# One transpose for two token stacks, a bias folded by transfers, and a later x split

## The edit

The stacks of a batch's two tiles lie side by side in `s_tok` (64 columns each) and are transposed together; each tile then has its own 64 rows of `c_st`, and the other tile's rows of `stack` are zero. `bsum` is folded from 128 rows to 8 by four rounds of a transfer (upper half of the rows to the lower partitions) and a VectorE addition; the 8 rows are split and stored into `c_st` for both tiles, and meet 16 columns of ones. In every batch the routing of the second tile stands behind the first sum of outputs (`c12`), and the split of the next batch's x is reordered; in the first batch all of it comes behind the exponentials and the first copies. The loads of `c_st` double from three to six per batch.

```diff
+BROWS = 8
+HALF_ROWS = LC_ROWS + 2 * BROWS
+STACK = TPB * HALF_ROWS
...
+            def move_rows(n):
+                rows = P >> (n + 1)
+                if n:
+                    sp.wait_ge(s_fold, n)
+                sp.dma_start(folding[0:rows, :], bsum[rows:2 * rows, :]).then_inc(s_moved, 16)
...
+            move_rows(0)
             sp.wait_ge(s_free, NB * QP + NB)
+            load_c(lambda part: as_f32(p_hl[0:R, part, :]), tiles=(0,))
+            move_rows(1)
+            load_c(lambda part: as_f32(p_hl[0:R, part, :]), tiles=(1,))
+            move_rows(2)
...
+            move_rows(3)
+            sp.wait_ge(s_bparts, 2)
+            for h in range(TPB):
+                for part in (HI, LO):
+                    row = h * HALF_ROWS + LC_ROWS + part * BROWS
+                    sp.dma_start(as_f32(c_st[row:row + BROWS, :]), as_f32(p_hl[0:BROWS, part, :])).then_inc(s_brows, 16)
...
+            def copy_stacks(b):
+                act.wait_ge(s_tr, b + 1)
+                for h in range(TPB):
+                    act.activation(stack[rows_of_tile(h), h, :], ps[T_BANK][rows_of_tile(h), 0:P], ACT.Copy).then_inc(s_stack, 1)
...
                 weighted_high(t + 1)
                 copy_first_out(b, 1)
+                if b == 0:
+                    for quadrant in (A11, A21, A12, A22):
+                        x_high(1, quadrant)
...
+            def fold_bias_sums(n):
+                rows = P >> (n + 1)
+                dve.wait_ge(s_bacc, NB * 2 * KT)
+                dve.wait_ge(s_moved, 16 * (n + 1))
+                if n:
+                    dve.wait_ge(s_fold, n)
+                dve.tensor_tensor(bsum[0:rows, :], bsum[0:rows, :], folding[0:rows, :], ALU.add).then_inc(s_fold, 1)
...
                 routing(t)
-                routing(t + 1)
                 dve.wait_ge(s_p1, b + 1)
...
                 dve.tensor_tensor(c12, half_sums(B_BANK), c21, ALU.add).then_inc(s_u2, 1)
+                routing(t + 1, between=lambda: weighted_low(t))
                 if b == 0:
-                    weighted_low(t)
+                    weighted_low(t + 1)
                 if b < B - 1:
                     x_low(b + 1, 0, A11)
                     x_low(b + 1, 1, A21)
+                if b:
+                    weighted_low(t + 1)
+                if 0 < b < B - 1:
                     x_low(b + 1, 2, A12)
...
             for q in range(2, MT):
                 pe.wait_ge(s_clo, q - 1)
                 for b in range(NB):
                     row_tile_block(q, b)
-                    if q == MT - 1 and b == 0:
-                        pe.wait_ge(s_const, 1)
-                        pe.wait_ge(s_bparts, 2)
-                        bias_sums(0)
-                        bias_sums(1)
-                    if q == MT - 1 and b == 1:
-                        bias_sums(2)
...
+            def transpose_stacks(b):
+                pe.wait_ge(s_tlo, TPB * b + TPB)
+                pe.matmul(ps[T_BANK][:, 0:P], s_tok[:], ident[:], start=True, stop=True).then_inc(s_tr, 1)
...
+            def first_stack_products(b):
+                pe.wait_ge(s_stack, TPB * b + TPB)
+                pe.wait_ge(s_c, 16 * TPB * len(STACK_P) * (b + 1))
+                if b == 0:
+                    pe.wait_ge(s_brows, 16 * TPB * 2)
                 lo, hi = BLOCKS[0]
+                for h in range(TPB):
+                    stack_product(h, CONV_BANK[h], lo, hi, skip=R).then_inc(s_eg, 1)
...
                 first_block(t)
-                first_block(t + 1, between=[(2, lambda: transpose_stack(t)), (5, lambda: first_stack_product(t))])
+                first_block(t + 1)
...
-                product(b, P1, A_BANK, True, between=[(1, lambda: transpose_stack(t + 1)), (3, lambda: first_stack_product(t + 1))])
+                product(b, P1, A_BANK, True, between=[(1, lambda: transpose_stacks(b)), (3, lambda: first_stack_products(b))])
...
-                product(b, P2, A_BANK, False)
+                product(b, P2, A_BANK, False, between=[(3, lambda: transpose_weighted(t))])
+                if b:
+                    pe.wait_ge(s_side21, b)
+                product(b, P4, D_BANK, True)
                 stack_product(0, A_BANK, *half_cols[1], skip=SIDE)
...
-                product(b, P4, D_BANK, True, between=[(1, lambda: transpose_weighted(t))])
```

More of the change, by code:

```diff
@@ L62 @@
 LC_ROWS = len(STACK_P) * R
-ONE_ROWS = (64, 96)
-STACK = ONE_ROWS[-1] + 1
+BROWS = 8
+HALF_ROWS = LC_ROWS + 2 * BROWS
+STACK = TPB * HALF_ROWS
+assert STACK == P
 T_BANK, W_BANK = 6, 7
@@ L150, in adaln_ffn @@
         ident = sb("ident", [P, P], F32R)
-        s_tok = sb("s_tok", [P, STACK + 1], F32R)
+        s_tok = sb("s_tok", [P, STACK], F32R)
         stack = sb("stack", [STACK, 2, P], F32R)
@@ L170, in adaln_ffn, with rows_of_tile @@
         t1, b12, t2, t3, t4 = (tmp[:, n, :] for n in range(5))
+        folding = tmp[:].rearrange("p n w -> p (n w)")[:, 5 * HALF - W:5 * HALF]
+        def rows_of_tile(h):
+            return slice(h * HALF_ROWS, (h + 1) * HALF_ROWS)
         p_dram = nc.dram_tensor("p_dram", [2, P, W], F32).ap()
@@ L201, in adaln_ffn @@
         s_bparts = sem("bias_products_in_parts")
-        s_bias = sem("bias_summed")
-        s_bhi = sem("bias_high")
-        s_blo = sem("bias_ready")
+        s_moved = sem("bias_rows_moved")
+        s_fold = sem("bias_rows_folded")
+        s_brows = sem("bias_rows_ready")
         s_const = sem("constants_ready")
@@ L212, in adaln_ffn @@
         s_bzero = sem("bias_sums_cleared")
-        s_zero = sem("stack_and_c_preset")
+        s_zero = sem("stack_preset")
         s_as = sem("lora_a_slot_ready")
@@ L348, in load_x, with load_c @@
                              xT[TPB * b:TPB * b + TPB].rearrange("h p w -> p h w")).then_inc(s_x, 16)
-            def load_c(p_rows):
-                for n, part in enumerate(STACK_P):
-                    sp.dma_start(as_f32(c_st[n * R:(n + 1) * R, :]), p_rows(part)).then_inc(s_c, 16)
+            def load_c(p_rows, tiles=range(TPB)):
+                for h in tiles:
+                    for n, part in enumerate(STACK_P):
+                        row = h * HALF_ROWS + n * R
+                        sp.dma_start(as_f32(c_st[row:row + R, :]), p_rows(part)).then_inc(s_c, 16)
+            def move_rows(n):
[3 more added lines that the diff above has]
+                sp.dma_start(folding[0:rows, :], bsum[rows:2 * rows, :]).then_inc(s_moved, 16)
             spill_first(0)
@@ L368, in _ @@
             load_row_tile(6, rows_of(7))
-            sp.wait_ge(s_zero, 1)
+            sp.wait_ge(s_tg, 4 * (NJ - 1))
+            sp.wait_ge(s_bacc, NB * 2 * KT)
+            move_rows(0)
             sp.wait_ge(s_free, NB * QP + NB)
-            load_c(lambda part: as_f32(p_hl[0:R, part, :]))
-            for part in (HI, LO):
-                sp.dma_start(p_dram[part], as_f32(p_hl[:, part, :])).then_inc(s_pst, 16)
+            load_c(lambda part: as_f32(p_hl[0:R, part, :]), tiles=(0,))
+            move_rows(1)
+            load_c(lambda part: as_f32(p_hl[0:R, part, :]), tiles=(1,))
+            move_rows(2)
             sp.wait_ge(s_clo, 7)
@@ L444, in _ @@
             pool.wait_ge(s_ident, 1)
-            step(pool.memset(as_f32(c_st[LC_ROWS // 32 * 32:ONE_ROWS[0], :]), 0.0))
-            step(pool.memset(as_f32(s_tok[:]), 0.0))
-            pool.memset(as_f32(s_tok[:, ONE_ROWS[0]:STACK:ONE_ROWS[1] - ONE_ROWS[0]]), 1.0).then_inc(s_zero, 1)
+            step(pool.memset(as_f32(stack[:]), 0.0))
+            pool.memset(as_f32(s_tok[:]), 1.0).then_inc(s_zero, 1)
             def right_sum_parts(n, j, raw, operand):
@@ L497, in _ @@
             lora_a_slot(0)
[L499 to L504, removed]
             first_sum_parts(3)
@@ L578, in tile_high @@
                     operand_high(mt, 2, B22)
[L580 to L585, removed]
             def p_high(b):
@@ L599, in left_sum_high, with token_stack_high @@
                 split_high(act, s_hl[n][:, HI, :, :], quadrants[raw_of_s[n]]).then_inc(s_shi, 1)
+            def token_stack_high(t):
+                act.wait_ge(s_first, t + 1)
+                col = t % TPB * HALF_ROWS
+                src = ps[CONV_BANK[t % TPB]][:, 0:R].unsqueeze(1).to_broadcast([P, 2, R])
+                split_high(act, s_tok[:, col + R:col + 3 * R].rearrange("p (m r) -> p m r", r=R), src).then_inc(s_thi, 1)
             for h in range(2):
@@ L611, in _ @@
                 x_high(0, quadrant)
+            act.wait_ge(s_free, NB * QP + NB)
+            for part in (HI, LO):
+                act.dma_start(p_dram[part], as_f32(p_hl[:, part, :])).then_inc(s_pst, 16)
             tile_high(6)
@@ L614, in _ @@
             g_block_high(7)
-            bias_high(0)
-            bias_high(1)
+            act.wait_ge(s_fold, 4)
+            act.wait_ge(s_pst, 32)
+            act.wait_ge(s_c, 16 * TPB * len(STACK_P))
+            split_high(act, p_hl[0:BROWS, HI, :], bsum[0:BROWS, :]).then_inc(s_bparts, 1)
             operand_high(7, 1, B21)
-            bias_high(2)
```

(89 more changed lines are left out.)

## The computation

```python
def cond(x, weight, bias, lora_a, lora_b, scale, adapter_id):       # 8 adapters, rank 16
    base = einsum('bsi,oi->bso', x, weight) + bias
    low = einsum('bsi,bri->bsr', x, lora_a[adapter_id])
    return base + scale[adapter_id][:, None, None] * einsum('bsr,bor->bso', low, lora_b[adapter_id])

def ffn(x, gate_w, base_w, base_b, lora_A, lora_B):                 # 8 experts, rank 16, top 2
    weights, selected = top_k(einsum('bsd,ed->bse', x, gate_w), 2)
    weights = softmax(weights, axis=2)
    w_full = sum(one_hot(selected, 8) * weights[..., None], axis=2)
    low = einsum('bsd,erd->ebsr', x, lora_A)
    lora_out = einsum('ebsr,eor,bse->bso', low, lora_B, w_full)
    return einsum('bsd,od->bso', x, base_w) + base_b + 2.0 * lora_out

out = x + ffn(cond(x, ...), ...)    # x: (8, 256, 1024) float32; weights 1024 x 1024
```

## Baseline

| | |
|---|---|
| median of 3 runs | 346.72 us (346.2 to 347.21) |
| the profiled execution: time, span | 347.44 us, 345.6 us |
| busy: PE / DVE / ACT / POOL | 340.9 / 220.5 / 100.4 / 96.4 us |
| granted TensorE clock, mean | 0.999 |
| chain that ended last, by engine | PE 93%, DMA 3%, DVE 3% |
| chain, first lines of the kernel | L1080 37%, L1001 26%, L1033 12% |

### Profiler output for the unedited kernel

How to read it: one execution, slowest core, us unless ns; L and a number is a source line. 1 busy time by engine, 2 the same in 40 slices (tenths; PEclk the granted TensorE clock), 3 DMA queues, 4 the chain that set the end, 5 groups by cost and what they waited for, 6 DMA issues and landing times.

```text
span 345.6 us, 5151 instructions
## 1 busy us (share of the span) xinstructions
PE 340.9 (99%) x1896; PEld 312.2 (90%) x1896; DVE 220.5 (64%) x569; ACT 100.4 (29%) x230; POOL 96.4 (28%) x101
## 2 busy tenths in 40 slices
PE   8999999999999999999999999999999999999995
PEld 7999999999999998899899899899889889989984
DVE  4997898975964287638456555673763753845722
ACT  6563104042043231513312323321431331341110
POOL 3002603722958561500500410230050050050000
PEclk9999999999999999999999999999999999999999
DMA  8951488273161497160151043034035016012002
GB/s 253 288 193 62 159 309 264 96 281 141 61 189 38 157 419 305 61 206 4 61 138 73 30 126 114 3 117 154 1 112 158 0 69 202 1 62 88 0 31 93
DMA packets 20733, 44.21 MB, mean 128 GB/s; under 512 B 4579, under 2 KB 12003, under 8 KB 20452
## 3 DMA queue, kind: packets, MB, share of 16 engines
q1 hardware_dynamic: 20274, 43.72, 36.9%
q10 hardware_dynamic: 434, 0.16, 0.2%
HBM read 27.54 MB, written 16.64 MB: 128 GB/s over the span
## 4 chain that ended last, share of the span: by engine, by line
PE 93%; DMA 3%; DVE 3%; ACT 0%; issue 0%; DVEq 0%; SPq 0%
PE ps L1080 37%; PE ps L1001 26%; PE ps L1033 12%; PE ps L992 8%; PE ps L1061 6%; DMA x_raw<-xT 3%; PE ps L1045 2%; PE ps L973 1%; DVE s L253 1%; DVE x L253 1%; PE ps L1057 0%; PE ps L1010 0%; PE ps L1042 0%; DVE o_sb L907 0%; ACT x L250 0%
## 5 line engine op out<-in xcount | busy, mean ns | idle before, releaser
L1001 PE MATMUL ps<-wf_hl,wc_hl 128*128 128x456 f32 (+1 forms) x504 | 89.4, 339 | 0.0
L1001 PEld LDWEIGHTS ps<-wf_hl,wc_hl 128*128 128x128 f32 x504 | 82.7, 188 | 6.4
L1033 PE MATMUL ps<-g,x 128*128 128x264 f32 x384 | 49.8, 285 | 0.0
L1033 PEld LDWEIGHTS ps<-g,x 128*128 128x128 f32 x384 | 48.7, 188 | 0.7
L1080 PE MATMUL ps<-back,s 128*128 128x456 f32 x192 | 45.0, 370 | 0.0
L1080 PEld LDWEIGHTS ps<-back,s 128*128 128x128 f32 x192 | 35.6, 188 | 4.5
L717 DVE SCALAR_TENSOR_TENSOR bsum<-wf_hl,bc,bsum 128x456 f32<-128x456 f32 (+1 forms) x48 | 35.5, 787 | 0.5 <-DVE tmp L793 0.2
L1080 PE MATMUL ps<-back,x 128*128 128x456 f32 x144 | 33.8, 370 | 0.0
L479 POOL TENSOR_TENSOR x_raw<-x_raw 128x512 f32<-128x512 f32 x8 | 10.3, 1291 | 77.3 <-DVE x L253 77.3
L250 ACT ACTIVATE s<-x_raw 128x512 fp32r<-128x512 f32 x32 | 19.2, 627 | 40.7 <-POOL x_raw L483 21.1
L1080 PEld LDWEIGHTS ps<-back,x 128*128 128x128 f32 x144 | 26.5, 188 | 2.6
(11 more groups left out here) (103 smaller groups left out, 448.8 us busy)
## 6 DMA issues: line engine op xcount, KB each, us to landing
x_raw<-xT SPq DMA_DIRECT2D x8, 1024.0 KB, 5.5
back<-t_dram SPq DMA_DIRECT2D x7, 912.0 KB, 8.4
t_dram<-stg SPq DMA_DIRECT2D x2, 2280.0 KB, 7.6
out<-o_sb SPq DMA_DIRECT2D x16, 256.0 KB, 2.1
out<-o_sb SPq DMA_DIRECT2D x16, 228.0 KB, 2.0
wc_raw<-wc SPq DMA_DIRECT2D x6, 512.0 KB, 3.5
wf_raw<-wf SPq DMA_DIRECT2D x5, 580.0 KB, 5.3
t_dram<-stg SPq DMA_DIRECT2D x2, 912.0 KB, 4.9
```

Source lines behind the costliest of these rows:

```text
L1001: ins = pe.matmul(block_sums(q, b), wc_hl[q % 2][:, a, k * P:(k + 1) * P], wf_moving[b][:, m, k, :], start=(k == 0 and n == 0), stop=(k == ...
L1033: ins = pe.matmul(ps[CONV_BANK[h]][:, 0:CW], x[:, 2 * h + i % 2, a, i // 2, :], g[:, m, i, :], start=(i == 0 and n == 0), stop=False, skip ...
```

## On the chip

The edit hardly moved the run time (-0.31%).

The changed kernel takes 345.67 us in the median of 7 runs (345.46 to 346.32), against 346.74 us before, also 7 runs: a ratio of 0.9969, with a 95% interval of 0.9959 to 0.9978. That is faster by 1.07 us, a small gain that is clear of the noise.

The account below looks back on a forecast made before the run. The prediction took TensorE to bound the kernel (93% of the chain that ended last); gains of 1.04 + 0.48 + 0.2 = 1.7 us off 346.74 us gave 345.0 us, with a range of 344.2 to 346.1.

Parts of the forecast that it names:

- The bias sums: Around the row tiles: removing six bias sums saves 0.64 us for four and 0.40 us for two, 1.04 us together.
- The fold taken as free: Under the last row tile: four foldings by transfers and VectorE additions, landing ten microseconds before the first stack product.
- The x split: First batch: x split moved behind the exponentials closes a small hole near 141 us before the expert products, 0.2 us.
- a risk: Every batch: routing and x split ahead of first outputs hold TensorE about 0.4 us, 3.2 us in all; 348.2 us.
- The transposes: Each batch: one of two stack transposes dropped, worth 0.06 us each, 8 x 0.06 = 0.48 us.
- The routing: First batch, first tile: begun near 129, ends near 133.4 us; the transpose wanting it comes near 133.8, little slack.
- The predicted 1.7 us: Whole kernel: total gain from bias sums, transposes and the closed hole, 1.04 + 0.48 + 0.2 us.

## Looking back

### Why the prediction was right in its direction and in its range, and where its steps missed

**The cause of the result.** TensorE bounds this kernel, and the change took work from it: 1.05 us of bias sums and 0.14 us in each batch, of which one transpose in the first block is 0.12 us. It gave most of that back in one place. The last transfers of the new bias fold held up other loads on SP, so the second batch's x came late. VectorE splits part of that x ahead of an output sum, and TensorE stood still for 1.52 us until the sum was written. The first batch takes 29.26 us; it takes 27.45 us when VectorE writes that sum first and splits x afterwards: 1.81 us lost. The kernel with that order took 344.44 us, a ratio to before of 0.9932; the change itself has 0.9969.

**The bias sums: right.** The forecast read 1.04 us from where the neighbouring products started; the row tiles got shorter by 1.05 us. The fold (four rounds of a transfer and a VectorE addition that replace the bias sums) is also in time: its last move is issued by 119.63 us, and TensorE wants the result at 128.24 us, where it does not wait. The forecast had it land ten microseconds ahead of its use; the last issue ends 8.6 us ahead of it, so it was less.

**The fold taken as free: the step that failed.** The forecast said that the fold runs under the last row tile and that its result lands well ahead of its use, and so counted nothing for it. It asked when the result is needed and not what stands behind its transfers. SP issues in the order of its program: it waited for the split bias rows until 116.98 us, spent 2.83 us on their four moves, and only then began the return of 6.5 MB of right operands (seven transfers of 912 KB), at 119.81 us instead of 115.91 before. The next x lands behind that return, and ScalarE began to split it at 142.00 instead of 138.10 us. With the bias rows issued by ScalarE and nothing reordered on VectorE, the return began at 114.94 us and the split of x at 138.94 us, though x itself was issued as late as in the change; the wait was gone, and the kernel took 344.56 us. The Trainium skill (DMA: Bandwidth & Descriptors, Issuing engines are not separate DMA queues) says that issuing from several engines only saves the issuing engine's time, since all transfers share the same 16 DMA engines. The runs agree that no bandwidth was won: some 420 GB/s for most of the return in either case, and 260 to 340 GB/s for about 4 us of it when ScalarE issued the rows. What moving the issues saved here was SP's time ahead of the return, 4.87 us: 2.83 us of issuing and the rest a wait.

**The x split: half right.** The forecast counted 0.2 us for a hole near 141 us, which did go. Before, the expert products there started 0.25 us after the 0.62 us of the products ahead of them (140.65 to 141.52), and took 0.82 us instead of 0.69 to the next start: 0.38 us in all. The forecast also named a risk, that the routing and the split of x ahead of an output sum hold TensorE 0.4 us in every batch. The split did so in one batch, and cost 1.8 us there. The forecast took the split's place ahead of the outputs as new. It was not: before, all four quadrants were split ahead of the same sum, which was still written 2.7 us before its use. New was that x came 3.9 us later, while TensorE came to the sum 1.8 us earlier. In the second batch ScalarE waits 1.07 us for the next x too, but starts on it at 159.55 us, ten microseconds before the same sum (169.80 us); in the later batches it does not wait for the load.

**The transposes: too small.** The forecast took 8 x 0.06 = 0.48 us, the time from a transpose's start to the next start. By the period it is 0.146 us for each batch, 8 x 0.146 = 1.17 us. The start-to-start reading leaves out that the short products of the first block (264 columns) behind the break come slower: before, nine of them took 1.14 us, 0.127 us each, where an unbroken block needs 5.80/48 = 0.121. With one more transpose put back into the first block of the changed kernel the period grew by 0.12 us. The Trainium skill (TensorE: Matmul & The Clock Gate, Back-to-back issue gap) says that the isolated gap of a matmul is too low for few columns, because it has no part for the weight load. The measured 0.12 against 0.06 us for 128 columns goes the same way; that the weight load is the reason here, no run shows.

**The routing: right, with less slack than forecast.** The first tile's routing on VectorE was to end near 133.4 us in the first batch and ended at 133.38. TensorE came to the transpose that wants it at 133.44 us and not near 133.8; the product behind the transpose started 0.09 us after it, so nothing was lost.

**The sum again.** 1.05 + 1.17 + 0.38 = 2.6 us of gain, 1.81 us lost in the first batch, leaves 0.8 us. The profiled executions give the same from the start of the row tiles to the start of the last write: 310.90 us before (31.25 to 342.15), 310.05 after (31.08 to 341.13), 0.85 us less, and 308.27 with the sum ahead of the splits (30.78 to 339.05), 2.63 us less. The measured times differ by 1.07 and 2.4 us (346.86 to 344.44). The few tenths between them are no larger than what the start adds: it varies from 30.25 to 31.53 us among kernels whose code up to there is the same. The predicted 1.7 us lay between the two, because a gain read too low and a wait not foreseen partly cancel. That the measured time lies in the forecast range is therefore in part luck.

### What to carry to other kernels

Work taken off the bounding engine and given to transfers is not free because its result comes in time: look at what is issued behind it on the same engine, and follow that to the next wait. Where an engine with several duties waits for a load, put the sum that the bounding engine wants ahead of the work on that load. The price of a small matmul between others is read from the length of the whole stage with and without it, not from its start to the next start.

### What was not expected of the hardware

Fewer partitions do not shorten a VectorE addition: the four folds with 64, 32, 16 and 8 rows of 1160 elements took 1.36, 1.35, 1.35 and 1.93 us. While that last one ran, GpSimd was adding in SBUF as well, and both took long. From the timelines of DVE and of POOL after:

```profile
111.51 1.93 DVE L851 TENSOR_TENSOR bsum<-bsum,tmp 8x1160 f32<-8x1160 f32 x1 [1.17 <-DMA tmp<-bsum]
...
114.83 2.12 DVE L262 TENSOR_TENSOR p_hl<-bsum,p_hl 8x1160 fp32r<-8x1160 f32 x1
```

```profile
112.18 3.55 POOL L506 TENSOR_TENSOR x_raw<-x_raw 128x512 f32<-128x512 f32 x1
115.81 2.30 POOL L508 TENSOR_TENSOR x_raw<-x_raw 128x512 f32<-128x512 f32 x1
118.18 1.30 POOL L510 TENSOR_TENSOR x_raw<-x_raw 128x512 f32<-128x512 f32 x1
```

GpSimd's addition of 128 x 512 elements takes 1.29 us in the kernel before, where VectorE stands idle beside it (113.09 us), and 3.55 us here, where VectorE for most of the time adds and subtracts operands that both lie in SBUF. The Trainium skill (GPSIMD Engine Reference, Specifications) says that GpSimd shares its ways into SBUF with VectorE and contends with instructions that have two inputs there; the lengths here agree with that, but no run separated it. TensorE did not wait for either.
